# Cross-attention and feed-forward block: the last feed-forward group gets its own PSUM banks, a later GpSimd sum, and halves in its last unit, result and store

## What was changed

Five things are altered, all in the last group or right before it.

1. GpSimd's sum of unit 14 waits for one thing more: that DVE has done `f_round` of unit 13 (`actq1_ready` at 7).
2. DVE leaves `f_out` of group 6 out of its place in group 7 and does it later, after the last unit's rounding.
3. The last unit's sum and rounding on DVE become two of each, on 512 columns, one per chunk of hidden features.
4. PE adds up group 7 in `banks_s[0]`, not in `bank_o`: tiles 0 and 1 in its first bank, tiles 2 and 3 in its second, with a bias product of 256 columns for each. It no longer waits for `y_ready`. Unit 1's products go chunk by chunk, and the end of each half of the tiles is signalled.
5. ACT's rounding, DVE's addition to `x_all` and the store work on the two halves (256 columns, 128 KB each); the two stores stand behind SP's loop.

```
 sync:
-            with sp.Fori(0, GROUPS) as g:
+            with sp.Fori(0, GROUPS - 1) as g:
...
+            t0 = TILES - GT
+            sp.wait_ge(S["tail_ready"], 1)
+            sp.dma_start(out_tok[:, t0:t0 + 2, :], x_all[:, P * t0:P * (t0 + 2)].rearrange("p (t d) -> p t d", t=2)).then_inc(S["y_stored"], 16)
+            sp.wait_ge(S["tail_ready"], 2)
+            sp.dma_start(out_tok[:, t0 + 2:t0 + 4, :], x_all[:, P * (t0 + 2):P * (t0 + 4)].rearrange("p (t d) -> p t d", t=2)).then_inc(S["y_stored"], 16)
 gpsimd, f_interpolate:
                 if gr + 1 < GROUPS:
                     wait(pool, "frac_ready", n + UNITS + 1)
+                else:
+                    wait(pool, "actq1_ready", gr)
 scalar:
-            round_out_ff(GROUPS - 1)
+            for half in range(2):
+                act.wait_ge(S["tail_proj"], half + 1)
+                y = banks_s[0][:, GTOK * half:GTOK * half + 2 * DIM]
+                a.activation(y, y, ACT.Identity, bias=round_out[:]).then_inc(S["tail_rounded"], 1)
 vector, group and after it:
-                if gr >= 1:
+                if 1 <= gr < GROUPS - 1:
                     f_out(gr - 1)
...
-            v.tensor_tensor(y_raw[1][:], g_lo[(UNITS * GROUPS - 1) % 3][:], y_raw[1][:], ALU.add).then_inc(S["gelu1_done"], 1)
-            f_round(last, 1)
-            f_out(last)
+            dve.wait_ge(S["ff_proj"], last)
+            for c in range(2):
+                cols = slice(GTOK * c, GTOK * c + GTOK)
+                v.tensor_tensor(y_raw[1][:, cols], lo[:, cols], y_raw[1][:, cols], ALU.add).then_inc(S["tail_sum"], 1)
+            for c in range(2):
+                dve.wait_ge(S["tail_sum"], c + 1)
+                v.tensor_scalar(act_q[1][:, c, :], y_raw[1][:, GTOK * c:GTOK * c + GTOK], ROUND / FIX, ROUND / FIX,
+                                ALU.add, ALU.subtract).then_inc(S["tail_act"], 1)
+            f_out(last - 1)
+            for half in range(2):
+                dve.wait_ge(S["tail_rounded"], half + 1)
+                xs = x_all[:, last * GTOK + 2 * DIM * half:last * GTOK + 2 * DIM * half + 2 * DIM]
+                v.scalar_tensor_tensor(xs, banks_s[0][:, GTOK * half:GTOK * half + 2 * DIM], ROUND / FIX, xs,
+                                       ALU.subtract, ALU.add).then_inc(S["tail_ready"], 1)
 tensor:
-            for gr in range(GROUPS):
+            for gr in range(GROUPS - 1):
                 group(gr)
-            down(GROUPS - 1, 1)
+            down(GROUPS - 2, 1)
+            last = GROUPS - 1
+            pe.wait_ge(S["hz_ready"], UNITS * GROUPS)
+            for half in range(2):
+                bias(banks_s[0][:, GTOK * half:GTOK * half + 2 * DIM], B_2, DIM, 2)
...
+            pe.wait_ge(S["actq0_ready"], GROUPS)
+            for t in range(GT):
+                for c in range(2):
+                    t_.matmul(out_tile(t), act_q[0][:, c, P * t:P * t + P], w2[:, c, :], start=False, stop=False)
+            for c in range(2):
+                pe.wait_ge(S["tail_act"], c + 1)
+                for t in range(GT):
+                    product = t_.matmul(out_tile(t), act_q[1][:, c, P * t:P * t + P], w2[:, 2 + c, :],
+                                        start=False, stop=(c == 1 and t % 2 == 1))
+                    if c == 1 and t % 2 == 1:
+                        product.then_inc(S["tail_proj"], 1)
```

More of the change, by code:

```diff
@@ L205, in xattn_ffn @@
             seg_ready frac_ready glo_ready ghi_ready rise_ready slope_done gelu0_done gelu1_done actq0_ready actq1_ready
-            actq0_used ff_proj ffr_ready y_ready y_stored""".split()
+            actq0_used ff_proj ffr_ready y_ready y_stored tail_sum tail_act tail_proj tail_rounded tail_ready""".split()
         S = {n: ctx.enter_context(nc.semaphore(n)) for n in names}
@@ L292, in _ @@
                              x_all[:, bass.ds(g * GTOK, GTOK)].rearrange("p (t d) -> p t d", t=GT)).then_inc(S["y_stored"], 16)
-            sp.wait_ge(S["y_stored"], 16 * GROUPS)
+            t0 = TILES - GT
[3 more added lines that the diff above has]
+            sp.dma_start(out_tok[:, t0 + 2:t0 + 4, :], x_all[:, P * (t0 + 2):P * (t0 + 4)].rearrange("p (t d) -> p t d", t=2)).then_inc(S["y_stored"], 16)
+            sp.wait_ge(S["y_stored"], 16 * (GROUPS + 1))
         @block.gpsimd
@@ L867, in _ @@
             last = GROUPS - 1
+            lo = g_lo[(UNITS * GROUPS - 1) % 3]
             dve.wait_ge(S["slope_done"], UNITS * GROUPS)
-            v.tensor_tensor(y_raw[1][:], g_lo[(UNITS * GROUPS - 1) % 3][:], y_raw[1][:], ALU.add).then_inc(S["gelu1_done"], 1)
-            f_round(last, 1)
-            f_out(last)
+            dve.wait_ge(S["ff_proj"], last)
[12 more added lines that the diff above has]
+                                       ALU.subtract, ALU.add).then_inc(S["tail_ready"], 1)
         @block.tensor
@@ L1123, in _, with out_tile @@
             transpose_x2(2)
-            for gr in range(GROUPS):
+            for gr in range(GROUPS - 1):
                 group(gr)
-            down(GROUPS - 1, 1)
+            down(GROUPS - 2, 1)
[3 more added lines that the diff above has]
+                bias(banks_s[0][:, GTOK * half:GTOK * half + 2 * DIM], B_2, DIM, 2)
+            def out_tile(t):
+                c0 = GTOK * (t // 2) + DIM * (t % 2)
+                return banks_s[0][:, c0:c0 + DIM]
+            pe.wait_ge(S["actq0_ready"], GROUPS)
[9 more added lines that the diff above has]
+                        product.then_inc(S["tail_proj"], 1)
 _INS = ['x', 'ctx_1024', 'L0_xattn_Wq', 'L0_xattn_bq', 'L0_xattn_Wkv', 'L0_xattn_bkv', 'L0_xattn_q_gamma',
```

## The program it belongs to

```
h = layernorm(x) @ w1 + b1            # 128 -> 512
h = round(h); h = piecewise-linear GELU of h (33 breakpoints); h = round(h)
out = round(h @ w2 + b2)              # 512 -> 128
x = x + out
```

## Baseline

| what | us |
|---|---|
| median of the runs (lowest, highest) | 237.03 (234.72, 237.31) |
| the profiled execution: its own time | 238.52 |
| its span, first to last instruction | 236.7 |
| DVE busy in it | 192.4 |
| PE busy in it | 183.9 |
| PE's mean granted clock, as a share of 2.4 GHz | 0.945 |

### One profiled run, no edit

One profiled execution on the slowest core, in us unless ns is written; L12 is line 12 of the kernel. 1 busy time (PEld: TensorE's weight loads), 2 busy tenths in 40 slices (PEclk: granted clock), 3 DMA queues, 4 the chain that ended last, 5 costly groups with the idle time before them and its releaser, 6 DMA issues.

```text
span 236.7 us, 8272 instructions
## 1 busy us (share of the span) xinstructions
PE 183.9 (78%) x3227; PEld 140.8 (59%) x3227; DVE 192.4 (81%) x344; ACT 146.5 (62%) x227; POOL 129.6 (55%) x175
## 2 busy tenths in 40 slices
PE   1177959889888888888887789439999999875562
PEld 0165748767667666676675544237767656645562
DVE  6868886988898888988888458699799999999751
ACT  2123755777667686677685676947787887875001
POOL 4547657586877677877775322326344553465200
PEclk9999976999999999999999999967999999997777
DMA  2441110111001111000000000000101101101011
GB/s 81 120 125 47 47 41 11 47 47 44 18 26 44 44 44 35 11 21 22 4 6 3 3 3 0 1 0 0 44 0 48 44 0 47 44 0 44 0 47 44
DMA packets 14542, 7.46 MB, mean 32 GB/s; under 512 B 1075, under 2 KB 14390, under 8 KB 14521
## 3 DMA queue, kind: packets, MB, share of 16 engines
q1 hardware_dynamic: 14104, 6.97, 10.3%
q10 hardware_dynamic: 416, 0.20, 0.3%
HBM read 5.06 MB, written 2.10 MB: 30 GB/s over the span
## 4 chain that ended last, share of the span: by engine, by line
DVE 30%; POOL 23%; PE 19%; issue 17%; ACT 4%; DVEq 2%; DMA 1%; SPq 1%; POOLq 1%; ACTq 0%
POOL y_raw L399 6%; PE bank_o L1077 6%; DVE xn_all L605 4%; POOL qk_hat L335 4%; DVE act_q L828 4%; DVE frac L807 3%; POOL rstd L313 3%; PE banks_s L1062 3%; DVE g_hi L814 3%; POOL xn L311 3%; POOL rstd L329 3%; DVE y_raw L822 2%; POOL xn L316 2%; PE g_hi L911 2%; DVE stats L594 2%
## 5 line engine op out<-in xcount | busy, mean ns | idle before, releaser
L399 POOL TENSOR_TENSOR y_raw<-g_lo,y_raw 128x1024 f32<-128x1024 f32 x15 | 35.4, 2363 | 38.1 <-DVE frac L807 38.1
L1077 PEld LDWEIGHTS bank_o<-w,act_q 128*128 128x128 f32 x256 | 36.5, 224 | 8.1 <-DVE act_q L828 7.3
L1077 PE MATMUL bank_o<-w,act_q 128*128 128x128 f32 x256 | 37.5, 310 | 3.1 <-DVE act_q L828 3.0
L451 ACT ACTIVATE probs<-banks_s 128x512 f32<-128x512 f32 x64 | 33.0, 602 | 3.1 <-PE banks_s L952 2.5
L1062 PE MATMUL banks_s<-x2T,w 128*128 128x512 f32 x60 | 31.1, 600 | 0.0
L938 PE MATMUL g_hi<-ident,parts 128*128 128x128 f16 x256 | 20.5, 225 | 9.4 <-POOL parts L342 5.8
L342 POOL TENSOR_TENSOR parts<-qk_hat,parts 128x512 f16<-128x512 f32 x16 | 18.6, 1160 | 14.3 <-DVE parts L629 14.3
L441 ACT ACTIVATE partsT<-g_hi 128x1024 f16<-128x1024 f16 x16 | 16.4, 1024 | 14.3 <-PE g_hi L938 14.2
L422 ACT ACTIVATE xcT<-bank_in 128x512 f32<-128x512 f32 x16 | 9.6, 597 | 22.7 <-PE bank_in L898 22.7
L520 ACT ACTIVATE g_hi<-seg,gelu_hi 128x1024 f32<-128x1024 f32 x16 | 17.9, 1118 | 9.3 <-DVE y_raw L822 9.3
L938 PEld LDWEIGHTS g_hi<-ident,parts 128*128 128x128 f16 x256 | 15.2, 100 | 13.8 <-issue 7.4
(11 more groups left out here) (103 smaller groups left out, 413.4 us busy)
## 6 DMA issues: line engine op xcount, KB each, us to landing
x_all<-in_x_dram SPq DMA_DIRECT2D x16, 128.0 KB, 2.3
c_in<-in_ctx_dram SPq DMA_DIRECT2D x16, 128.0 KB, 2.1
out_dram<-x_all SPq DMA_DIRECT2D x8, 256.0 KB, 2.3
w<-in_L_ffn_w_dram SPq DMA_DIRECT2D x2, 256.0 KB
wkv_raw<-in_L_xattn_Wkv_dram ACTq DMA_DIRECT2D x1, 128.0 KB, 2.5
bkv_rep<-in_L_xattn_bkv_dram SPq DMA_DIRECT2D x1, 128.0 KB
wq_raw<-in_L_xattn_Wq_dram ACTq DMA_DIRECT2D x1, 64.0 KB, 2.3
b_rows<-in_L_xattn_bq_dram SPq DMA_DIRECT2D x4, 0.4 KB
```

Source lines behind the costliest of these rows:

```text
L399: g.tensor_tensor(y_raw[u][:], g_lo[n % 3][:], y_raw[u][:], ALU.add).then_inc(S[f"gelu{u}_done"], 1)
L451: a.activation(probs[i][:].rearrange("p t g n -> p (t g n)"), bank_s(i), ACT.Exp).then_inc(S["probs_ready"], 1)
L1077: last = t_.matmul(out, act_q[u][:, c, P * t:P * t + P], w2[:, CH // UNITS * u + c, :], start=False, stop=(u == UNITS - 1 and t == GT - 1 ...
```

## Timing with the edit

Change in run time: -3.2%.

The changed kernel takes 228.91 us (227.8 to 229.91, six runs) against 236.94 for the kernel before (six runs, among them the three named above); the ratio is 0.968, with a 95% interval of 0.9623 to 0.9737, so it saves 7.6 us, between 6.2 and 8.9. The forecast was 230.3 within 228.0 to 234.0, and a gain of 6.7. The second comparison, on another occasion, gave 229.16 against 236.74 and 0.9697 (0.9635 to 0.976).

What follows compares the result with a forecast made beforehand. The end bounds: work in a row, one engine at a time, with a held rounding and PE's low clock. Gains 4.30 + 1.69 + 0.49 + 0.2 = 6.7 from 237.03 give 230.3 us, range 228.0 to 234.0.

Steps and rivals of the forecast that it cites:

- The hold: DVE's rounding of unit 13 held by GpSimd's sum of unit 14, 2.15 us longer; moving the sum behind gives 0.69.
- PE's start: PE begins group 7's rows at 222.48 instead of 226.78, 4.30 us earlier.
- PE's clock: PE's last 32 rows run at full clock, 3.90 us against 5.59, another 1.69 gained.
- rival A: PE's clock falls all the same in the end's rows: gain 3.0 to 5.1, typically 232.3 us; chance 0.16.
- The last unit's halves: DVE's sum and rounding of unit 15 in 512-column halves hide behind PE's rows; costed at nothing.
- The read-out: ACT's and DVE's last steps on 256 columns: only the second half on the path, 0.92 against 1.41, gain 0.49.
- The store: Result stored as two 128 KB halves: gain of 0.2 us taken, between 0.5 and a loss of 1.8.
- The bad end: The second store lands only after the first: a loss of 1.8 us.
- B: The hold moves to DVE's rise and slope of unit 15: gain 4.6, time 232.4 us; chance 0.05.
- C: Something else made unit 13's rounding 2.84, so it stays long: gain 4.5, time 232.5 us; chance 0.05.
- D: Engines wait for code loads at new instructions of the end: slower, 238.7 us with four waits; chance 0.02.
- the term of 4.30: Earlier start of PE's group 7 block, 4.30 us, in the forecast's sum.

Runs made afterwards that it cites:

- e1: Kernel before with one edit: GpSimd's sum of unit 14 waits for the rounding of unit 13; 233.42 us, ratio 0.9845, length 14.9.
- e2: Changed kernel without GpSimd's new wait, all else kept; 232.11 us, ratio 0.9779, length 14.6.
- e3: Changed kernel with f_out of group 6 back in its old place, ahead of unit 14's rounding; 232.45 us, ratio 0.9758, length 13.7.
- e10: Changed kernel with unit 14's rounding also in halves and the last upper end in freed PSUM banks; 228.45 us, ratio 0.9669, length 11.5.
- e7: Changed kernel with the last unit's sum and rounding undivided on DVE; 228.07 us, ratio 0.9711, length 11.5.
- e8: e3 plus products of no use (3 and 7) in PE's two waits to keep the clock; 229.34 us, ratio 0.9743, length 12.0.
- e4: Kernel before plus products of no use (11 and 6) in PE's two idle stretches of the end; 233.9 us, ratio 0.9848, length 15.5.

## Review

### Why the prediction was right

Its direction, mechanism and range held; the median lies 1.4 below the forecast, of which the terms of the sum, below, account for 0.5; the rest is within the spread of the runs. Point by point, on the profile after:

- **The hold.** Right, and shown from both sides by e1 and e2. The sum's delay behind the rounding was covered as said: GpSimd's sum ends at 219.88, the slope at 220.21. What makes the rounding liable and the rise and slope not is open: these two read `g_hi` in PSUM and the rounding does not, but no run here tests that.
- **PE's start.** The block of group 7 starts 4.18 behind the rounding of unit 13 (4.30 forecast, 8.60 before).
- **PE's clock.** It held, the forecast's choice against rival A; the last 32 rows save 1.75 (1.69 forecast). But e1, e3 and e10 show how near rival A lay: waits of 2.17, 1.86 and 2.18 in front of PE's rows went with a granted clock of 0.50, which made the rows 1.1 to 1.6 longer each time. In one respect it held by luck. The forecast wait of 0.9 ahead of `down(6, 1)` (0.77 measured) hangs on `down(6, 0)` running at the low clock and so ending late, as it did before (3.12) and in the change (3.21); the prediction does not name this. In e10 `down(6, 0)` took 1.95, and that wait became 2.18.
- **The last unit's halves** hide, costed at nothing; e7 makes them 0.1 to 0.2.
- **The read-out.** ACT's and DVE's part saves 0.47 (0.49 forecast). Two ACT halves take 0.89 together and the first 0.46 by itself, near the 0.43 from the two rows; the estimate of 0.49 from ScalarE: Activation LUTs of the Trainium skill is about as near. The prediction had the first half past both engines in time; its row on ACT ends at 224.75, 0.05 behind PE's last, so the second half waits that long for ACT.
- **The store** is the term that was mis-sized: 0.56 for 0.2. I had taken the price from loads; stores of 128 KB land in 1.9, 0.4 earlier than those of 256 KB, and 0.16 comes from leaving the loop, which I had not costed. The bad end, a second store that lands only after the first, did not come: both land 1.9 behind their issue. The estimate from the Trainium skill's DMA: Bandwidth & Descriptors, 0.3 by the bytes alone, points the right way and is less than the 0.40 measured.

The terms add up to 4.42 + 1.75 + 0.47 + 0.56 = 7.2, the measured difference in length; 6.7 had been forecast, and both lie within the 6.2 to 8.9 of the runs. The prediction's base was good for about a microsecond only: what happened ahead of the end moved the profiled span by another 1.5, which no term of mine covered.

Rivals B and C are out: rise and slope take 1.23 beside the sum, and the rounding 0.69. So is D, since no engine stood still at a new row; the largest gap without a releaser in the chain is DVE's 0.91 at 219.02, inside the row of the slope.

What the order and the bank give was booked together with the hold in the term of 4.30. Of the 4.42 measured, the sum's wait gives 3.6 (2.15 of the hold and 1.5 of PE's clock on `down(6, 1)`): e1's block of group 7 starts 4.97 behind the rounding (214.90 to 219.87), against 8.60 before. The order gives 0.7 (e8). What is left, some 0.1, goes to the bank, which was not run by itself; without it, though, the order could not be changed.

### What to carry to other kernels

An instruction that takes four times its usual time can be a wait that the profile books as work: look for what ran on the neighbouring engine and ended just before it did, and put that behind the instruction if it has slack. In an end made of short bursts, cost TensorE's clock as a term of its own, and try products of no use in its waits first; here 17 of them gave 3.1 us with no other edit. A part left out can cost more than its own price when the clock falls in the longer wait, as in e3, so compare lengths and clocks, not totals.

### What was not expected of the hardware

Stores of 128 KB landed in 1.9 us where loads of the same size take 2.1 to 2.3, and 0.4 earlier than stores of 256 KB. The clock was closer to falling than I had thought: in the changed kernel waits of PE of 0.77 and 1.17 left it at 1.00, and in e3 one of 1.86 went with rows that began at 1.00 (223 to 224) and read 0.50 from 225 to 226. The length of the wait alone does not decide it: the same wait of 2.84 ahead of `down(6, 0)` left the clock at 1.00 in e2, e4 and e10 (16 rows in 1.95), and in all the other kernels that have it these rows ran at the low clock (3.0 to 3.2).
